# Attention in periods of two key blocks, with maxima of four heads from 32-row tiles

## What was changed

A period is two key blocks of one query tile (one block where the number of blocks is odd). In a period TensorE computes all scores, then a turn and a shift where one falls there, then the maxima, then all values of the period before. Maxima use the high parts of queries and keys alone, which are also laid out by head over the 128 partitions (`qn`, `kn`): four matmuls with a contraction of 32 rows, each from its own 32 rows of the array, into banks 0 to 3, and one reduction of all four. Scores, shifts and turns share a ring of three banks (4 to 6), which ScalarE empties; there is one output bank (7) in place of two. The negation of the shift and the copy of the turned output go from VectorE to ScalarE.

```diff
+        BLOCKS = 2
+        BANKS = 3
+        periods = [(Q, list(range(j, min(j + BLOCKS, tile(Q) + 1)))) for Q in range(NQ)
+                   for j in range(0, tile(Q) + 1, BLOCKS)]
+        count = lambda Q: tile(Q) // BLOCKS + 1
-                units = [(0, 1)] if w <= CH // 2 else [(0,), (1,)]
-                events += [("max", Q, c, w, hp, us) for us in units for hp in range(HG // 2)]
+                events += [(Q, c, w, us) for us in ([(0, 1)] if w <= CH // 2 else [(0,), (1,)])]
+        def events_of(p):
+            Q = periods[p][0]
+            a, np = p - first_period[Q], count(Q)
+            todo = max_events(Q + 2) if Q + 2 < NQ else []
+            return todo[len(todo) * a // np:len(todo) * (a + 1) // np]
+        def shift_in(p):
+            Q = periods[p][0]
+            return Q + 1 if Q + 1 < NQ and p == first_period[Q] + min(1, count(Q) - 1) else None
+        turn_in = {last_period[Q] + 2: Q for Q in range(NQ)}
+        for p, (Q, js) in enumerate(periods):
+            items += [("scores", Q, j, u) for j in js for u in range(U)]
+            items += [("turn", turn_in[p])] if p in turn_in else []
+            items += [("shift", shift_in(p))] if shift_in(p) is not None else []
-            side_bank = lambda n: 2 * (n % 2)
-            score_bank = lambda u: 4 + u
-            out_bank = lambda Q: 6 + Q % 2
+            item_bank = lambda n: 4 + n % BANKS
+            OUT = 7
...
 TensorE
-                            for b in range(2):
-                                mm = nc.tensor.matmul(psum[:, bank + b, m * w:(m + 1) * w], qs[r][0:SR, u * HG + 2 * hp + b, cols],
-                                                      ks[pair(Q)][0:SR, c * CH:c * CH + w],
-                                                      start=(m == 0 or not diag), stop=not diag)
+                def ring(i, e):
+                    n = item_index[e]
+                    pe.wait_ge(s_ex, i * NI + max(n + 1, BANKS))
+                    return item_bank(n)
+                def turn(i, Q):
+                    bank = ring(i, ("turn", Q))
+                    pe.wait_ge(s_oc, i * NQ + Q + 1 + 1)
+                    for h in range(HG):
+                        mm = nc.tensor.transpose(psum[:, bank, h * P:(h + 1) * P],
+                                                 o_t[:, Q % 2, h * P:(h + 1) * P], ident[:, :])
+                    mm.then_inc(s_it, 1)
+                def values(i, Q, js):
+                    if js[0] == 0:
                         pe.wait_ge(s_oc, i * NQ + Q + 1)
+                    for j in js:
+                        n = step_index[(Q, j)]
+                        pe.wait_ge(s_ex, i * NI + item_index[("scores", Q, j, U - 1)] + 1 + BANKS)
+                        for u in range(U):
+                            mm = nc.tensor.matmul(psum[u * VW:(u + 1) * VW, OUT, :], vs[pair(Q)][:, j, :],
+                                                  probs[:, n % RING, u, :], start=(j == 0), stop=(j == tile(Q)))
+                        mm.then_inc(s_pv, 1)
+                def maxima(i, e):
...
+                    pe.wait_ge(s_read, i * NE_ + event_index[e] + 1)
+                    diag = c * CH + w == tile(Q) * P + P
+                    for m, u in enumerate(us):
+                        for h in range(HG):
+                            rows = slice(h * D, (h + 1) * D)
+                            mm = nc.tensor.matmul(psum[:, h, m * w:(m + 1) * w], qn[r][rows, u, cols],
+                                                  kn[pair(Q)][rows, c * CH:c * CH + w],
+                                                  start=(m == 0 or not diag), stop=not diag)
...
+                    for p, (Q, js) in enumerate(periods):
+                        for j in js:
+                            scores(i, Q, j)
+                        if p in turn_in:
+                            turn(i, turn_in[p])
+                        if shift_in(p) is not None and not late_shift(p):
+                            shift(i, shift_in(p))
+                        for e in events_of(p):
+                            maxima(i, e)
+                        if p > 0:
+                            values(i, *periods[p - 1])
...
 ScalarE
+                    for p, (Q, js) in enumerate(periods):
+                        for j in js:
+                            exps(i, Q, j)
+                        if p in turn_in:
+                            copy_turned(i, turn_in[p])
+                        if shift_in(p) is not None and not late_shift(p):
+                            negate(i, shift_in(p))
+                        for q in range(NQ):
+                            if last_period[q] + 1 == p:
+                                copy_out(i, q)
...
 VectorE
+                    nc.vector.reduce_max(out, psum[:, 0:HG, 0:m * w].rearrange("p h (u w) -> p h u w", w=w), axis=AX.X
+                                         ).then_inc(s_read, 1)
```

More of the change, by code:

```diff
@@ L293, in attention, with max_events @@
         column = lambda Q: tile(Q) % QC * P
+        BLOCKS = 2
+        RING = 4
+        BANKS = 3
+        PARTS = QT // QC
         steps = [(Q, j) for Q in range(NQ) for j in range(tile(Q) + 1)]
         NS = len(steps)
[L296 to L302, removed]
+        periods = [(Q, list(range(j, min(j + BLOCKS, tile(Q) + 1)))) for Q in range(NQ)
+                   for j in range(0, tile(Q) + 1, BLOCKS)]
+        NP = len(periods)
+        count = lambda Q: tile(Q) // BLOCKS + 1
+        first_period = {Q: [q for q, _ in periods].index(Q) for Q in range(NQ)}
+        last_period = {Q: first_period[Q] + count(Q) - 1 for Q in range(NQ)}
+        step_index = {s: n for n, s in enumerate(steps)}
+        def max_events(Q):
             events = []
@@ L307, in max_units @@
                 w = min(CH, keys - c * CH)
-                units = [(0, 1)] if w <= CH // 2 else [(0,), (1,)]
-                events += [("max", Q, c, w, hp, us) for us in units for hp in range(HG // 2)]
-            return events
[L312 to L325, removed]
+                events += [(Q, c, w, us) for us in ([(0, 1)] if w <= CH // 2 else [(0,), (1,)])]
+            return events
+        def events_of(p):
[3 more added lines that the diff above has]
+            return todo[len(todo) * a // np:len(todo) * (a + 1) // np]
@@ new lines, in shift_in @@
+        def shift_in(p):
+            Q = periods[p][0]
+            return Q + 1 if Q + 1 < NQ and p == first_period[Q] + min(1, count(Q) - 1) else None
+        late_shift = lambda p: count(periods[p][0]) == 1
+        turn_in = {last_period[Q] + 2: Q for Q in range(NQ)}
+        events = max_events(0) + max_events(1) + [e for p in range(NP) for e in events_of(p)]
+        NE_ = len(events)
+        event_index = {e: n for n, e in enumerate(events)}
+        items = [("shift", 0)]
+        for p, (Q, js) in enumerate(periods):
+            items += [("scores", Q, j, u) for j in js for u in range(U)]
+            items += [("turn", turn_in[p])] if p in turn_in else []
+            items += [("shift", shift_in(p))] if shift_in(p) is not None else []
@@ L326, in attention @@
+        items += [("turn", turn_in[p]) for p in range(NP, NP + 2) if p in turn_in]
+        NI = len(items)
+        item_index = {e: n for n, e in enumerate(items)}
+        assert len(set(turn_in)) == NQ and len(item_index) == NI and len(event_index) == NE_
+        assert NS % RING == 0 and NC % SLOTS == 0
         PIECES = NSPLIT // ROUNDS // NC
@@ L330, in attention @@
             qs = [sb(st, f"qs{r}", [SR + 1, U * HG, CH], f32r) for r in range(SLOTS)]
+            qn = [sb(st, f"qn{r}", [P, U, CH], f32r) for r in range(SLOTS)]
             ks = [sb(st, f"ks{r}", [SR + 1, T], f32r) for r in range(2)]
+            kn = [sb(st, f"kn{r}", [P, T], f32r) for r in range(2)]
             vs = [sb(st, f"vs{r}", [P, QT, VW]) for r in range(2)]
@@ L334, in attention @@
             o_t = sb(st, "o_t", [P, 2, HG * P])
+            turned = sb(st, "turned", [P, 2, HG, U, D + 1])
             attn = sb(st, "attn", [P, 2, U, HG, D])
@@ L344, in attention @@
             s_k = [sem(st, f"s2_k{r}") for r in range(2)]
-            s_side, s_read = sem(st, "s2_side"), sem(st, "s2_read")
-            s_sc, s_ex, s_pv, s_oc = sem(st, "s2_sc"), sem(st, "s2_ex"), sem(st, "s2_pv"), sem(st, "s2_oc")
-            s_mf, s_row, s_turn = sem(st, "s2_mf"), sem(st, "s2_row"), sem(st, "s2_turn")
+            s_it, s_ex, s_pv, s_oc = sem(st, "s2_it"), sem(st, "s2_ex"), sem(st, "s2_pv"), sem(st, "s2_oc")
+            s_mx, s_read, s_mf, s_row = sem(st, "s2_mx"), sem(st, "s2_read"), sem(st, "s2_mf"), sem(st, "s2_row")
+            s_rden, s_norm = sem(st, "s2_rden"), sem(st, "s2_norm")
             s_at = [sem(st, f"s2_at{r}") for r in range(2)]
@@ L361, in load_queries @@
                     of = lambda part: q_dram[part, 2 * p:2 * p + 2]
+                    pool.dma_start(qn[r][:, :, :].bitcast(f32),
```

(211 more changed lines are left out.)

4 lines of the change are left out of this document (2 added, 2 removed).

## What the kernel has to compute

```python
# b, t, H, D = 4, 2048, 16, 32; HID = 512
q = apply_rope((hidden @ Wq.T).reshape(b, t, H, D).transpose(0, 2, 1, 3))
k = apply_rope((hidden @ Wk.T)[:, None]); v = (hidden @ Wv.T)[:, None]
scores = jnp.einsum('bhqd,bokd->bhqk', q, k) * D ** -0.5
scores = jnp.where(tril, scores, -jnp.inf)
attn = jnp.einsum('bhqk,bokd->bhqd', softmax(scores), v)
return attn.transpose(0, 2, 1, 3).reshape(b, t, HID) @ Wo.T
```

## The kernel as it stood

| | |
|---|---|
| median of three runs | 5698.6 us (5694.02 to 5705.62) |
| the profiled execution's own time | 5693.35 us |
| its span | 5691.6 us |
| TensorE matmul (PE) busy | 4956.2 us (87%) |
| VectorE (DVE) busy | 2416.4 us (42%) |
| ScalarE (ACT) busy | 1827.4 us (32%) |

### Profiler output for the unedited kernel

One profiled execution on the slowest core, in us unless ns is written; L12 is line 12 of the kernel. 1 busy time (PEld: TensorE's weight loads), 2 busy tenths in 40 slices (PEclk: granted clock), 3 DMA queues, 4 the chain that ended last, 5 costly groups with the idle time before them and its releaser, 6 DMA issues. The chain is left out here.

```text
span 5691.6 us, 77128 instructions
## 1 busy us (share of the span) xinstructions
PE 4956.2 (87%) x22116; PEld 3069.9 (54%) x22117; DVE 2416.4 (42%) x3466; ACT 1827.4 (32%) x3382; POOL 722.8 (13%) x862
## 2 busy tenths in 40 slices
PE   6769999899998999899998996888899999999420
PEld 5544444444444444444444665777688878888410
DVE  3336654465545655466543444222222222222067
ACT  1114455344553445444553221111122222222100
POOL 0001001100111100110000004400011111111045
PEclk9879999999998999999999998999999999999765
DMA  4452112311112211321112443222221122111468
GB/s 163 162 142 66 33 34 72 106 42 43 51 57 90 61 33 43 99 71 34 33 41 102 154 146 132 79 79 79 88 82 59 59 96 99 58 58 58 188 213 270
DMA packets 201364, 508.53 MB, mean 89 GB/s; under 512 B 29161, under 2 KB 49514, under 8 KB 198074
## 3 DMA queue, kind: packets, MB, share of 16 engines
q0 software_dynamic: 59488, 225.17, 13.7%
q1 hardware_dynamic: 132450, 263.93, 13.1%
q10 hardware_dynamic: 9216, 16.78, 0.8%
HBM read 311.49 MB, written 193.77 MB: 89 GB/s over the span
## 5 line engine op out<-in xcount | busy, mean ns | idle before, releaser
L541 DVE TENSOR_REDUCE mparts<-psum 128x2 f32<-128x1024 f32 (+3 forms) x1152 | 1331.4, 1166 | 1081.5 <-PE psum L444 632.3
L513 ACT ACTIVATE probs<-psum 128x512 f32<-128x512 f32 x2176 | 1181.9, 594 | 1447.5 <-PE psum L470 1150.1
L483 PE MATMUL psum<-probs,vs 128*64 128x512 f32 x4352 | 1172.8, 618 | 0.0
L784 PE MATMUL psum<-wbuf,e_xh 128*128 (+1 forms) x3200 | 944.3, 377 | 108.0 <-issue 105.0
L470 PE MATMUL psum<-qs,ks 97*128 97x512 f32 x2176 | 835.4, 463 | 20.5 <-DMA qs<-mrow 20.5
L470 PEld LDWEIGHTS psum<-qs,ks 97*128 97x128 f32 x2176 | 337.8, 190 | 895.7 <-ACT probs L513 645.0
L444 PE MATMUL psum<-ks,qs 96*128 96x512 f32 (+3 forms) x2560 | 745.7, 387 | 59.4 <-DMA qs<-q_dram 31.7
L784 PEld LDWEIGHTS psum<-wbuf,e_xh 128*128 128x128 f32 x3200 | 597.1, 191 | 186.7 <-issue 137.5
L784 PE MATMUL psum<-wbuf,e_xl 128*128 (+1 forms) x1600 | 591.7, 370 | 0.0
L444 PEld LDWEIGHTS psum<-ks,qs 96*128 96x128 f32 x2560 | 465.7, 196 | 154.3 <-DMA qs<-q_dram 31.8
L799 PE MATMUL psum<-wbuf,e_hh 112*128 (+1 forms) x1600 | 514.2, 402 | 3.0 <-DVE e_hl L876 3.0
(11 more groups left out here) (161 smaller groups left out, 3971.5 us busy)
## 6 DMA issues: line engine op xcount, KB each, us to landing
wbuf<-w_dram SPq DMA_DIRECT2D x18, 2816.0 KB, 13.7
qs<-q_dram POOLq DMA_DIRECT2D x96, 512.0 KB, 7.3
r_dram<-y SPq DMA_DIRECT2D x136, 256.0 KB, 2.0
raw<-in_w_all POOLq DMA_DIRECT2D x32, 792.0 KB, 10.3
w_dram<-whi POOLq DMA_DIRECT2D x32, 792.0 KB, 3.7
w_dram<-wlo POOLq DMA_DIRECT2D x32, 792.0 KB, 5.1
xt<-in_x_t POOLq DMA_DIRECT2D x16, 1024.0 KB, 8.0
q_dram<-qhi SPq DMA_DIRECT2D x64, 256.0 KB, 2.1
```

What stands on the lines that cost most here:

```text
L483: mm = nc.tensor.matmul(psum[u * VW:(u + 1) * VW, out_bank(Q), :], vs[pair(Q)][:, j, :], probs[:, n % RING, u, :], start=(j == 0), stop=(j ...
L513: nc.scalar.activation(probs[:, n % RING, u, :], psum[:, score_bank(u), :], ACT.Exp, scale=SCALE).then_inc(s_ex, 1)
L541: nc.vector.reduce_max(out, psum[:, bank:bank + 2, 0:m * w].rearrange("p h (u w) -> p h u w", w=w), axis=AX.X).then_inc(s_read, 1)
L784: mm = nc.tensor.matmul(psum[:, bank, 0:F], a[:, k, :], w(P, part, col + k * F, F), start=(k == 0 and n == 0), stop=(k == KC - 1 and n == 2))
```

## On the chip

The edit cost 0.9% of the run time.

| | before | after |
|---|---|---|
| median | 5700.9 us | 5752.3 us |
| ratio, 95% interval | | 1.009 (1.007 to 1.011) |
| profiled execution, own time / span | 5693.35 / 5691.6 us | 5743.77 / 5742.2 us |
| mean granted TensorE clock over the span | 0.943 | 0.922 |
| TensorE matmul busy | 4956.2 us | 4759.8 us |

The kernel became slower by 0.9%, though TensorE is busy for 196 us less. In the lines of the kernel after, L471 is the score matmul, L515 that of the maxima, L498 the values, L560 the exponential, L608 the reduction, L475 and L521 the causal masks, L481 the shift, L487 the turn.

The account below looks back on a forecast made before the run. The prediction took TensorE to bound the attention, with room on VectorE and ScalarE. A gain of 305 us less 125 for reduction waits and 65 for turn and shift left 115, so 5584 us, range 5450 to 5740.

Parts of the forecast that it names:

- gain of a period of two blocks, 512 times: TensorE in the attention: a period takes about 3.7 us where two steps cost 4.26, near 0.6 less, 305 us over 512.
- waits for the reduction, in 56 periods with two groups of maxima: One set of four banks makes maxima wait for the reduction, near 2.25 us each, 14 periods a round, 125 us.
- turn and shift in one period, 112 times: Behind the scores each waits for one more exponential in the three-bank ring; output copy delays the first: 0.6 us, 65 us.
- The sum: TensorE's period of two blocks: fourth score done at 1.43 us, maxima about 0.3, values 1.95, about 3.7 us.
- The fourth score: Last score matmul of a period waits for the first exponential, starts at about 1.15 us and is done at 1.43.
- The rival to slower: The 32-row tiles of the maxima do not overlap: 576 groups take 0.7 us more each, about 5990 us; slower had 0.25.

## Review

### Why the prediction was wrong

The forecast was 115 us faster; the kernel became 51 us slower. The main cause of the outcome is the single set of four banks for the maxima. Where a period (two blocks of keys taken together) holds two groups of maxima, the second waits mostly 1.85 to 2.4 us for the reduction of the first, 128 us in all, and the granted TensorE clock falls behind these waits, which costs about 72 us more. Over the attention TensorE did its work in 197 us less, but stood idle for 245 us more. With the reduction cut to a quarter of its columns (the matmuls unchanged) the kernel took 5604 us, 1.6% faster than before the change in place of 0.9% slower.

The second cause, of the same order, is that the last of a period's four score matmuls waits for an exponential to free one of three banks, 102 us in 429 waits. With the first group of maxima moved into that wait the kernel took 5548 us, 2.5% faster than before the change. Part of this gain belongs to the first cause, since the waits for the reduction fell in that run from 128 to 88 us too; how the two divide exactly is not shown.

The steps of the forecast beside what was measured (a period without anything special takes 3.92 us, two steps before took 4.26):

| step of the forecast | forecast | measured |
|---|---|---|
| gain of a period of two blocks, 512 times | about 0.6 us, 305 us | 4.26 - 3.92 = 0.34 us, 174 us if all 512 gained it |
| waits for the reduction, in 56 periods with two groups of maxima | 125 us | 128 us, 57 waits |
| clock behind these waits | not priced | 1.3%, about 72 us |
| turn and shift in one period, 112 times | 0.6 us more, 65 us | 4.82 - 3.92 = 0.90 us, of which 0.56 + 0.20 are the transposes: 0.14 us, 16 us |

- **The period was mis-sized, and this is the step with the largest error.** The sum gave 3.7 us. The fourth score was done 1.61 in place of 1.43 us after the first began: it started when forecast (1.19 against 1.15) but, alone between two changes of work, it held TensorE 0.42 us, where the forecast took half of the 0.56 of a pair. The four matmuls of 32 rows took 0.44, not 0.3; the values 1.87, not 1.95. With the maxima moved into the wait the period took 3.63 us.
- **The gain was also taken for every period.** A period without maxima took 3.48 us after, where two steps without maxima took 2 x 1.67 = 3.34 before. In the halves of the rounds in which the tiles shrink, where all such periods are (16 of 72), the kernel gained 4 us of 302 in one round, and about 2 us on average over the four.
- **The clock was left out, and it belonged to the step that was right.** The wait for the reduction was priced to 3 us; that TensorE runs at half clock after it was not. Half clock rose from 92 to 356 us in the attention. With nine useless matmuls in each of these waits, which stayed as long, it was 155 us, and the kernel went from 5752 to 5671 us, by the ratios to the kernel before 1.3%: this part of the cause is shown by itself. The Trainium skill ("TensorE: Matmul & The Clock Gate", section "HAM oscillation") tells of a kernel in which a wait of about 3 to 5 us between bursts sends the clock back to its lower level each time. The trace agrees on the fall, with a granted clock of 0.59 in the 4.16 us behind a wait, but here behind a wait of 2.38 us.
- **The rival to slower was the wrong one.** The row tiles do run side by side: four matmuls in 0.44 us where two of 96 rows took 0.56. With two heads at a time in the same periods the kernel took 5894 us, 3.6% slower than before the change. The Trainium skill (the same page, section "Measured speedup vs the span model") states a speedup of 3.07 for four row tiles at 512 columns; by the times here it is less, 2 x 0.56 / 0.44 = 2.5, counted to the start of the next work.
- **Turn and shift were overpriced.** The trace has no wait of a turn or a shift for an exponential; that the fourth score had already waited for the banks is a likely reason, not tested.

The terms of the table come close: 174 - 128 - 72 - 16 = -42, so 42 us slower, where 51 were measured. Some of this is luck. The waits for the row of maxima at the starts of the rounds rose too (20 to 64 us), and the periods without maxima lost instead of gaining; these terms are not in the sum and must be offset by others, which were not tried one by one.

### What to carry to other kernels

When a buffer goes from two sets to one, find every place where two uses follow each other, and price the wait and then, where the trace shows the clock falling behind such waits, the stretch behind it at the lower clock; here that added more than half of the wait again. When work is grouped into longer batches over a small ring, look for the one item that finds no free slot, and put independent work in front of it. A gain per period measured on one kind of period holds only for that kind: count the kinds first.

### What the runs showed of the hardware

- Work that does nothing made the kernel faster: nine matmuls of constants, 2.12 us, in each wait of 1.85 to 2.4 us took 1.3% off the whole, with the waits as long as without them.
- An operation of VectorE whose operands both lie in SBUF was held up by GpSimd. Before, the normalisation read one operand from PSUM and took 423 to 426 ns in all 128 cases. Two of them began during a subtraction of GpSimd and took no longer. After, it reads both from SBUF, and three of the 128 took 3.0 to 3.75 us, each one begun during such a subtraction (3.56 us) and ended just behind it. Three more, begun during a cast of GpSimd, took 0.49 to 1.54 us. All six ended 0.28 to 0.29 us behind the GpSimd operation. The longest:

```profile
1903.40 3.56 POOL L401 TENSOR_TENSOR wlo<-raw,whi 128x1584 fp32r<-128x1584 f32 x1 [0.18 <-POOL whi L399]
1903.50 3.75 DVE L620 TENSOR_TENSOR attn<-turned,rden 128x256 f32<-128x256 f32 x1
1907.17 2.28 DVE L608 TENSOR_REDUCE mparts<-psum 128x4 f32<-128x2048 f32 x1
```

The reduction behind it came late, and the next maxima waited 1.10 us for it; of the 57 waits for a reduction this is the only one outside a period with two groups. The Trainium skill ("SBUF — State Buffer", section "SBUF: two separate sides") says that the two engines share a pair of ports under an exclusive lock, which VectorE also needs for an operation with two SBUF inputs; the trace agrees. It is small here, six cases of 128.
